# Attention scores as 32-row TensorE tiles instead of block-diagonal operands

## The chip, the cores and the metric

The kernel runs on one core of one Trainium2 chip. The metric is the device time of one execution in microseconds (us).

## What is computed

Eight sequences (x and a context, 128 tokens of 512 each) go through a cross attention with 16 heads and a gated feed-forward block, both with a residual sum:

```python
y = proj(...)                      # x @ W.T + bias, as (b, h=16, s=128, dk=8, m=4)
qh, kh, vh = interfere(...)        # y + 0.1 * amp * y @ interference, over m
scores = einsum('bhqdm,bhkdm->bhqkm', qh, kh) / sqrt(dk)
weights = softmax(scores, axis=3)  # over the 128 keys, for each m apart
out = einsum('bhqkm,bhkdm->bhqdm', weights, vh)
x = x + out.reshape(b, s, 512) @ Wo.T + bo
x = x + (silu(ln(x) @ Wg.T) * (ln(x) @ Wu.T)) @ Wd.T
```

`q` is projected from layernorm(x), `k` and `v` from the context. A score is thus a product over only dk = 8 numbers, and a head has M = 4 of them side by side.

## The kernel before

Everything is float32. For TensorE a value is split into a rounded part and a rest (`H` and `L`, type fp32r), and a product is the sum of H·H, H·L and L·H (`product`, L774: 12 matmuls of 512 columns for one [128, 512] result). For the scores these three PARTS are put below each other as contraction rows: 8 rows × 3 = 24 rows for each m, 96 for the four.

**Attention.** The program is one list of steps `g` with jobs placed on it by tables of numbers (`OPERANDS`, `RESULTS`, ...); each engine walks the same list in order. A step of the kernel before is one head (128 of them). In step g TensorE makes

- A: the scores [q, (m, k)] of head g (L804), `Qst` (96 rows) as weights against `Kbd`, the block-diagonal form of the keys. VectorE takes their negated maximum over k (`mx`, L642). Banks 0 and 1 of PSUM alternate by head.
- B, 12 heads later: the transposed scores [k, (m, q)] (L892), `Kst` against the block-diagonal `Qbd`, and on top of them a second matmul (L894) that adds the negated maximum, from `nmbd` and a selector. Banks 2 and 3 alternate. ScalarE takes exp into `PT` (L550).
- V, 14 heads later: the weights times the values, eight matmuls in four column tiles (L911), three heads to a region of banks 4 and 5; ScalarE copies a full region to `reg` (L559).

GpSimd builds the block-diagonal `Kbd` and `Qbd` by masks (`spread`, L421), four heads at a time.

**Jobs of a batch.** Beside the heads of batch b the operands of batch b+1 are made: `proj` (K, Q, V; bias added by VectorE into the one buffer `kq`, L689), `xT`, and `stack`: `kq` is transposed (L857), split by ScalarE (`kqH`, L450) and VectorE (`kqL`, L602), written by three DMAs into a scratch in DRAM (L332) and read back as 96 rows with one (L344). The results of batch b-1 follow: `norm_out`, `oT`, `out` (Wo and residual), `norm2`, `x2T`. The VectorE work between `out` and `x2T` is `xres`, `stats`, `mv`, `ve`, a power on GpSimd, `on` (L724 to L730). Jobs take turns on banks 6 and 7, so a job first waits until the one two before it has been read out (`BEFORE`). All DMAs are issued by SyncE (SP) in list order; the context of a batch (`cin`) is one of them, and `split_ctx` on ScalarE (`cH`) and VectorE (`cL`) waits for it.

**Feed-forward.** The last jobs are the first two `gate` and `up` blocks; then comes a loop over 22 blocks of `down`, `gate` and `up` (L925, L774) which TensorE runs without a pause.

## Time and profile before

| | us |
|---|---|
| time, median of 3 runs (lowest to highest) | 539.28 (538.07 to 539.7) |
| profiled execution: span from first to last instruction | 540.6 |
| PE busy in it | 509.9 (94%) |
| VectorE / ScalarE / GpSimd busy | 278.8 / 189.1 / 194.3 |
| mean granted TensorE clock | 0.987 |

The span of the profiled execution is its own time here; it is 0.25% above the median of the runs. A busy PE is not one at its peak: matmuls are pipelined, and the shares are averages over stages.

### The profile page before, as it was taken

The page shows a single profiled execution, that of the slowest core. Times are in us where ns is not written, and L with a number is a line of the kernel's source. Part 1 is how long each engine was busy: PE and PEld are TensorE (multiplying, and loading weights), DVE is VectorE, ACT ScalarE, POOL GpSimd, SP SyncE. Part 2 cuts the span into 40 slices and gives each one's busy share as a digit, 9 for nine tenths or more (in the row PEclk, how much of TensorE's full clock was granted, in tenths as well). Part 3 has the DMA queues.
Part 4 walks back from the last instruction along what each step waited for, and adds up shares of the span by engine and source line. Part 5 has one row for each costly group of instructions (what it writes and reads, how often), then busy time and mean ns, then how long its engine had stood idle before and what let it go on. Part 6 is the DMA issues. An engine that isn't in the chain of part 4 may idle for free.

```text
span 540.6 us, 7992 instructions
## 1 busy us (share of the span) xinstructions
PE 509.9 (94%) x2940; PEld 348.8 (65%) x2940; DVE 278.8 (52%) x495; ACT 189.1 (35%) x405; POOL 194.3 (36%) x287
## 2 busy tenths in 40 slices
PE   4787779999999999999999999999999999999997
PEld 4774446465565565565664645478888878888885
DVE  3664824665656575666656487344454424222223
ACT  2341324534444445334345366513333311111110
POOL 3017553754846657656746585200000000000000
PEclk9898989999999999999999999999999999999999
DMA  7363633614706617426327057407525004000002
GB/s 232 138 186 87 173 101 86 175 52 136 196 21 176 157 41 202 109 78 184 91 85 209 20 161 267 118 21 255 160 72 149 32 1 149 8 0 1 1 1 78
DMA packets 65830, 59.58 MB, mean 110 GB/s; under 512 B 4896, under 2 KB 54048, under 8 KB 64256
## 3 DMA queue, kind: packets, MB, share of 16 engines
q1 hardware_dynamic: 65792, 59.07, 38.1%
q8 instruction: 24, 0.39, 0.3%
q14 instruction: 14, 0.11, 0.1%
HBM read 38.09 MB, written 20.97 MB: 109 GB/s over the span
## 4 chain that ended last, share of the span: by engine, by line
PE 83%; issue 5%; DMA 5%; DVE 3%; ACT 2%; SPq 1%; POOL 1%; POOLq 0%; ACTq 0%
PE PS L774 37%; PE PS L925 11%; PE PS L894 9%; PE PS L804 8%; PE PS L911 7%; PE PS L892 5%; DMA Qst<-stack_scratch 2%; DMA stack_scratch<-kqL 2%; PE PS L866 1%; PE PS L857 1%; PE PS L822 1%; DMA bcol<-in_bv_dram 1%; ACT reg L559 1%; DVE WL L602 1%; PE PS L874 1%
## 5 line engine op out<-in xcount | busy, mean ns | idle before, releaser
L421 POOL TENSOR_SCALAR Qbd<-Qst,mask 96x512 fp32r<-96x512 f32 x128 | 92.4, 736 | 67.5 <-PE PS L894 67.5
L642 DVE TENSOR_REDUCE mx<-PS 128x4 f32<-128x512 f32 x128 | 87.0, 688 | 41.4 <-PE PS L804 39.0
L550 ACT ACTIVATE PT<-PS 128x512 f32<-128x512 f32 x128 | 76.3, 596 | 76.8 <-PE PS L894 75.0
L421 POOL TENSOR_SCALAR Kbd<-Kst,mask 96x512 fp32r<-96x512 f32 x128 | 89.0, 710 | 30.9 <-DMA Kst<-stack_scratch 25.3
L804 PE MATMUL PS<-Kbd,Qst 96*128 96x512 f32 x128 | 63.5, 500 | 8.7 <-DMA Qst<-stack_scratch 6.1
L894 PE MATMUL PS<-nmbd,sel 64*128 64x512 f32 x128 | 63.6, 497 | 0.0
L892 PE MATMUL PS<-Qbd,Kst 96*128 96x512 f32 x128 | 55.8, 436 | 0.0
L911 PE MATMUL PS<-PT,Vpad 128*32 128x128 f32 x1024 | 54.5, 286 | 0.2 <-ACT PT L550 0.2
L894 PEld LDWEIGHTS PS<-nmbd,sel 64*128 64x128 f32 x128 | 23.5, 184 | 39.4 <-issue 39.4
L626 DVE SCALAR_TENSOR_TENSOR hu<-th,PS 128x512 f32<-128x512 f32 (+1 forms) x22 | 15.1, 686 | 62.4 <-ACT th L471 62.4
L804 PEld LDWEIGHTS PS<-Kbd,Qst 96*128 96x128 f32 x128 | 23.9, 188 | 34.7 <-issue 16.0
L911 PEld LDWEIGHTS PS<-PT,Vpad 128*32 128x32 f32 x1024 | 20.3, 108 | 31.1 <-issue 29.2
L471 ACT ACTIVATE th<-PS 128x512 f32<-128x512 f32 (+1 forms) x22 | 13.1, 597 | 68.5 <-PE PS L774 66.0
L458 ACT ACTIVATE hH<-hf 128x512 fp32r<-128x512 f32 (+1 forms) x22 | 13.9, 632 | 63.0 <-DVE hf L631 63.0
L774 PE MATMUL PS<-x2H,uH 128*128 128x512 f32 (+1 forms) x88 | 34.4, 391 | 0.0
L774 PE MATMUL PS<-x2H,gH 128*128 128x512 f32 (+1 forms) x88 | 34.4, 391 | 0.0
L774 PE MATMUL PS<-x2H,gL 128*128 128x512 f32 (+1 forms) x88 | 34.3, 390 | 0.0
L774 PE MATMUL PS<-x2L,uH 128*128 128x512 f32 (+1 forms) x88 | 34.3, 390 | 0.0
L774 PE MATMUL PS<-x2H,uL 128*128 128x512 f32 (+1 forms) x88 | 34.3, 390 | 0.0
L774 PE MATMUL PS<-x2L,gH 128*128 128x512 f32 (+1 forms) x88 | 34.3, 389 | 0.0
L925 PE MATMUL PS<-dH,hH 128*128 128x512 f32 (+1 forms) x88 | 34.3, 389 | 0.0
L925 PE MATMUL PS<-dL,hH 128*128 128x512 f32 (+1 forms) x88 | 34.3, 389 | 0.0
(111 smaller groups left out, 841.4 us busy)
## 6 DMA issues: line engine op xcount, KB each, us to landing
stack_scratch<-kqH SPq DMA_DIRECT2D x32, 256.0 KB, 2.8
Kst<-stack_scratch SPq DMA_DIRECT2D x8, 768.0 KB, 5.3
Qst<-stack_scratch SPq DMA_DIRECT2D x8, 768.0 KB, 5.8
stack_scratch<-kqL SPq DMA_DIRECT2D x16, 256.0 KB, 3.0
fin<-in_WgT_dram SPq DMA_DIRECT2D x10, 256.0 KB, 3.3
fin<-in_WuT_dram SPq DMA_DIRECT2D x10, 256.0 KB, 3.8
fin<-in_WdT_dram SPq DMA_DIRECT2D x10, 256.0 KB, 4.0
xin<-in_x_dram SPq DMA_DIRECT2D x8, 256.0 KB, 2.9
```

Of the source, the lines that this page charges most:

```text
L421: pool.tensor_scalar(bd[q % 2][:, :, m, :], st[b % ring][:, GH * u:GH * u + GH, :].bitcast(F32), mask96[:, m:m + 1], 1.0, ALU.mult, ALU.mu ...
L458: act.activation(hH[n % 2][0:mj, :], hf[0:mj, :], ACT.Copy).then_inc(hH_ready, 1)
L471: act.activation(th[0:mj, :], PS[0:mj, n % 2, :], ACT.Tanh, scale=0.5).then_inc(th_ready, 1)
L550: act.activation(PT[e % PTN][:, :, :], PS[:, 2 + e % 2, :].rearrange("p (m t) -> p m t", m=M), ACT.Exp, scale=DK ** -0.5).then_inc(exp_rea ...
L626: dve.scalar_tensor_tensor(out=hu[0:mj, :], in0=th[0:mj, :], scalar=1.0, in1=PS[0:mj, n % 2, :], op0=ALU.add, op1=ALU.mult).then_inc(hu_re ...
L642: dve.tensor_reduce(mx[:, :, h], PS[:, g % 2, :].rearrange("p (m t) -> p m t", m=M), AX.X, ALU.max, negate=True).then_inc(max_ready, 1)
L774: last = pe.matmul(out_, lhs(l, i), rhs(r, i), start=(k == 0), stop=(k == 3 * n - 1))
L804: pe.matmul(PS[:, g % 2, :], Qst[b % 2][:, h, :], Kbd[g // GH % 2][:, h % GH].rearrange("p m t -> p (m t)"), start=True, stop=True).then_i ...
L892: pe.matmul(PS[:, 2 + e % 2, :], Kst[b % KST][:, h, :], Qbd[e // GH % 2][:, h % GH].rearrange("p m t -> p (m t)"), start=True, stop=False)
L894: pe.matmul(PS[:, 2 + e % 2, :], sel[:, h % HALF, :], nmbd[e // HALF % 2][:, :, :].rearrange("p m t -> p (m t)"), start=False, stop=True). ...
L911: last = pe.matmul(PS[32 * m:32 * m + 32, 4 + rg % 2, 0:S], Vpad[b % 2][:, h, m, :], PT[v % PTN][:, m, :], start=(i == 0), stop=(h == regi ...
L925: last = pe.matmul(PS[:, 4 + t, :], a[n % 2][0:mj, t * S:t * S + S], c[j][0:mj, :], start=(j == 0 and k == 0), stop=(j == FB - 1 and k == 2))
```

## The change

A step is now a pair of heads (64 of them), and the scores are made in tiles of 32 contraction rows. Each m has a slot of 32 partitions in `Kst` and `Qst` (24 rows used), and each tile is one matmul of 128 columns for one m and one head, on its own row group of TensorE (`tile_position=(r0, 0)`). A pair has 8 tiles of A in banks 0 and 1, and 8 of B in banks 2 and 3; these are no longer alternated, so the four banks hold one pair each of A and B. Since two row groups may not write one bank at a time, A and B are each made in two halves (m = 0 and 2, then 1 and 3), A's and B's in turns, with waits of TensorE on its own `a_half` and `b_half`.

There is no `Kbd`, `Qbd`, `nmbd`, selector or `spread`. The negated maximum is two more contraction rows of B: rows 24 and 25 of each slot of `Kst` are ones (set once), and those of `Qst` get the maxima by DMA from `nmT`, in four `shift` jobs a batch instead of two. A stack goes straight from SBUF to SBUF with 12 DMAs of 64 KB. B and exp follow five steps after A. On ScalarE the exps and the region copies now stand ahead of a step's jobs. V is made a whole region at a time. All job tables are written anew.

Of lines that are only removed (`spread`, the old B and V in TensorE's loop, the old stack DMAs) nothing is shown below.

```diff
-ROWS = M * PARTS * DK
+SLOT = 32
+RROWS = PARTS * DK
+SROWS = RROWS + 2
 PER = 3
 REG = -(-H // PER)
-LAG_B = 12
-LAG_V = LAG_B + 2
-HALF = H // 2
-KST = 3
-PTN = 3
+PAIRS = H // 2
+LAGP = 5
+GROUPS = H // 4
+RING = 3
+PTN = 4
...
+OPERANDS = dict(norm=-2, split_ctx=-1, proj_k=2, xT=2, stack_k=3, proj_q=4, stack_q=5, proj_v=6)
+
+RESULTS = dict(shift=(2, 4, 6, 8), norm_out_0=12, norm_out_1=14, oT=15, out=16, norm2=16, x2T=17)
+
+PREPARE = dict(weights_v=-4, proj_v=-3, bias_v=-4, split_wo=-4, biasT=-4, bias_out=-1)
+
+WEIGHTS = dict(load=57, split=(58, 60, 62))
+
+BLOCKS = dict(x2=-3, load=1, gate=(2, 3), up=(5, 7), split=10)
+
...
+def regions(g):
+
+    out = []
+    for r in range(REG):
+        b, over = divmod(g - LAGP - 1 - region_last(r) // 2, PAIRS)
+        if over == 0 and 0 <= b < B:
+            out.append((b, r))
+    return out
...
+                        r = b % RING
+                        st = (Kst, Qst)[w][r]
+                        if b < RING:
+                            sp.wait_ge(ones_set, min(b, 1) + (b == 2) + 1)
+                        else:
+
+                            sp.wait_ge(b_ready, PAIRS * (b - RING + 1))
                         for part, src in enumerate(((kqH, kqL, kqH), (kqH, kqH, kqL))[w]):
+                            for m in range(M):
+                                r0 = SLOT * m + DK * part
+                                sp.dma_start(st[r0:r0 + DK, :, :].bitcast(F32),
+                                             src[w][:, m, :].bitcast(F32)).then_inc(stack_in[w][r], 16)
+                    if j[0] == "shift":
+                        u = j[2]
+                        q = GROUPS * j[1] + u
+                        ended(sp, *j)
+                        for p in range(2):
+                            sp.dma_start(Qst[j[1] % RING][RROWS + p:P:SLOT, 4 * u:4 * u + 4, :].bitcast(F32),
+                                         nmT[q % 2][4 * M * p:4 * M * (p + 1), :].bitcast(F32)).then_inc(nm_in[q % 2], 16)
                     if j[0] == "oT":
...
             for g in steps:
+                e = g - LAGP
+                if 0 <= e < B * PAIRS:
+                    if e == 0:
+                        ended(act, "bias_out")
+                        act.wait_ge(wo_low, 1)
+                    act.wait_ge(b_ready, e + 1)
+                    since(act, v_ready, 2 * (e - PTN + 1))
+                    for k in range(2):
+                        act.activation(PT[e % PTN][:, k, :, :], PS[:, 2 + k, :].rearrange("p (c t) -> p c t", c=4),
+                                       ACT.Exp, scale=DK ** -0.5).then_inc(exp_ready, 1)
+                for b, r in regions(g):
+                    act.wait_ge(v_ready, H * b + region_last(r) + 1)
+                    if b:
+
+                        multiplied(act, "norm_out", b - 1, int(r >= RC))
+                    act.activation(reg[r][:, :], PS[:, 4 + (REG * b + r) % 2, 0:S], ACT.Copy).then_inc(reg_ready, 1)
                 for j in at.get(g, []):
                     b = j[-1]
...
                     if j[0] == "shift":
-                        _, b, half = j
-                        k = 2 * b + half
+                        q = GROUPS * j[1] + j[2]
                         multiplied(act, *j)
 
-                        since(act, b_ready, HALF * (k - 1))
-                        for m in range(M):
-                            last = act.activation(nmbd[k % 2][:, m, :], ps[0:64, 0:S], ACT.Copy,
-                                                  scale=mask64[:, m:m + 1])
-                        last.then_inc(act_done, 1)
+                        since(act, nm_in[q % 2], 32 * (q // 2))
+                        high(nmT[q % 2][:, :], ps[0:2 * M * 4, 0:S])
                     if j[0] == "oT":
...
-                if 0 <= g < B * H:
-                    b, h = divmod(g, H)
+                if 0 <= g < B * PAIRS:
+                    b, i = divmod(g, PAIRS)
                     dve.wait_ge(a_ready, g + 1)
-                    dve.tensor_reduce(mx[:, :, h], PS[:, g % 2, :].rearrange("p (m t) -> p m t", m=M),
-                                      AX.X, ALU.max, negate=True).then_inc(max_ready, 1)
+                    for k in range(2):
+                        dve.tensor_reduce(mx[:, 2 * k:2 * k + 2, 2 * i:2 * i + 2],
+                                          PS[:, k, :].rearrange("p (m h t) -> p m h t", m=2, h=2),
+                                          AX.X, ALU.max, negate=True).then_inc(max_ready, 1)
+                    if i % 2:
+                        q = g // 2
+                        mine = mx[:, :, 2 * i - 2:2 * i + 2]
+                        dve.wait_ge(max_ready, 2 * g + 2)
+                        if q:
+                            multiplied(dve, "shift", (q - 1) // GROUPS, (q - 1) % GROUPS)
+                        dve.tensor_copy(nm[:, 0, :, :], mine).then_inc(nm_ready, 1)
+                        dve.wait_ge(nm_ready, 2 * q + 1)
+                        dve.tensor_tensor(nm[:, 1, :, :], mine, nm[:, 0, :, :].bitcast(F32), ALU.subtract
+                                          ).then_inc(nm_ready, 1)
                 for j in at.get(g, []):
                     b = j[-1]
                     n = JOB.get(j)
...
+            def scores(g):
+                e = g - LAGP
+                first, second = 0 <= g < B * PAIRS, 0 <= e < B * PAIRS
+                if first:
+                    b, i = divmod(g, PAIRS)
+                    if i == 0:
+                        for w in range(2):
+                            pe.wait_ge(stack_in[w][b % RING], 16 * PARTS * M * (b // RING + 1))
+                    since(pe, max_ready, 2 * g)
+                if second:
+                    c, k = divmod(e, PAIRS)
+                    if k % 2 == 0:
+                        q = e // 2
+                        pe.wait_ge(nm_in[q % 2], 32 * (q // 2 + 1))
+                    since(pe, exp_ready, 2 * e)
+                for half in range(2):
+                    if first:
+                        Q, K = Qst[b % RING], Kst[b % RING]
+                        if half:
+                            pe.wait_ge(a_half, g + 1)
+                        for h in range(2):
+                            for bank in range(2):
+                                r0 = SLOT * (2 * bank + half)
+                                last = pe.matmul(PS[:, bank, (2 * half + h) * S:(2 * half + h + 1) * S],
+                                                 Q[r0:r0 + RROWS, 2 * i + h, :], K[r0:r0 + RROWS, 2 * i + h, :],
+                                                 start=True, stop=True, tile_position=(r0, 0))
+                        last.then_inc((a_half, a_ready)[half], 1)
+                    if second:
+                        Q, K = Qst[c % RING], Kst[c % RING]
+                        if half:
+                            pe.wait_ge(b_half, e + 1)
+                        for h in range(2):
+                            for bank in range(2):
+                                r0 = SLOT * (2 * bank + 1 - half)
+                                last = pe.matmul(PS[:, 2 + bank, (2 * (1 - half) + h) * S:(2 * (1 - half) + h + 1) * S],
+                                                 K[r0:r0 + SROWS, 2 * k + h, :], Q[r0:r0 + SROWS, 2 * k + h, :],
+                                                 start=True, stop=True, tile_position=(r0, 0))
+                        last.then_inc((b_half, b_ready)[half], 1)
+
             for g in steps:
-                if 0 <= g < B * H:
-                    b, h = divmod(g, H)
-                    if h == 0:
-                        pe.wait_ge(stack_in[QW][b % 2], 16 * (b // 2 + 1))
-                    if h % GH == 0:
-                        pe.wait_ge(bd_built[KW], M * (g // GH + 1))
-                    since(pe, max_ready, g - 1)
-                    pe.matmul(PS[:, g % 2, :], Qst[b % 2][:, h, :],
-                              Kbd[g // GH % 2][:, h % GH].rearrange("p m t -> p (m t)"),
-                              start=True, stop=True).then_inc(a_ready, 1)
+                scores(g)
+                for b, r in regions(g):
+                    rg = REG * b + r
+                    if r == 0:
+                        ended(pe, "proj", VW, b)
+                    if rg < 2:
+
+                        ended(pe, *order[max(n for n in range(first_jobs) if BANK[n] == 4 + rg)])
+                    since(pe, reg_ready, rg - 1)
+                    for h in range(PER * r, region_last(r) + 1):
+                        v = PAIRS * b + h // 2
+                        pe.wait_ge(exp_ready, 2 * v + 2)
+                        for m in range(M):
+                            last = pe.matmul(PS[32 * m:32 * m + 32, 4 + rg % 2, 0:S], Vpad[b % 2][:, h, m, :],
+                                             PT[v % PTN][:, m // 2, 2 * (m % 2) + h % 2, :],
+                                             start=(h % PER == 0), stop=(h == region_last(r)),
+                                             tile_position=(0, 32 * m))
+                        last.then_inc(v_ready, 1)
                 for j in at.get(g, []):
                     b = j[-1]
```

Three places of the order. The first is TensorE around `out` and `x2T`. Before, behind the last matmul of `out` (L774) single heads follow (L860 the maxima's transposes, L892 and L894 B, L911 V, L804 A, L857 `stack`):

```order
L774 MATMUL PS<-WH,oTL 128x512
L860 MATMUL PS<-ident,nm 64x128 [waits nm_ready,dve_done]
L892 MATMUL PS<-Qbd,Kst 128x512 [waits exp_ready]
L894 MATMUL PS<-nmbd,sel 128x512
L911 MATMUL PS<-PT,Vpad 32x128 [waits exp_ready]
L911 MATMUL PS<-PT,Vpad 32x128 x3
L804 MATMUL PS<-Kbd,Qst 128x512 [waits max_ready]
L857 MATMUL PS<-ident,kq 128x128 [waits dve_done]
L857 MATMUL PS<-ident,kq 128x128 x3
L892 MATMUL PS<-Qbd,Kst 128x512 [waits exp_ready]
L894 MATMUL PS<-nmbd,sel 128x512
```

Then three more heads and the twelve matmuls of `proj` Q come before `x2T` (L874).

After, behind the last matmul of `out` (L751) there is one pair's scores (L796 A, L807 B) and then `x2T` (L898), which waits for `norm2` on VectorE:

```order
L751 MATMUL PS<-WH,oTL 128x512
L796 MATMUL PS<-Kst,Qst 128x128 [waits exp_ready,nm_in0,max_ready]
L796 MATMUL PS<-Kst,Qst 128x128 x3
L807 MATMUL PS<-Qst,Kst 128x128 x4
L796 MATMUL PS<-Kst,Qst 128x128 [waits a_half]
L796 MATMUL PS<-Kst,Qst 128x128 x3
L807 MATMUL PS<-Qst,Kst 128x128 [waits b_half]
L807 MATMUL PS<-Qst,Kst 128x128 x3
L898 MATMUL PS<-ident,on 128x128 [waits x2n_ready,act_done]
L898 MATMUL PS<-ident,on 128x128 x3
L796 MATMUL PS<-Kst,Qst 128x128 [waits exp_ready,max_ready]
```

What moved: `x2T` now follows `out` at the distance of one pair's scores, and the next pair waits for both of VectorE's reductions and both exps.

The second is SP in a steady batch. Before, from the key stack to the context:

```order
L332 DMA stack_scratch<-kqH 128x4x128 [waits dve_done]
L332 DMA stack_scratch<-kqL 128x4x128
L332 DMA stack_scratch<-kqH 128x4x128
L344 DMA Kst<-stack_scratch 96x2048 [waits kbd_built,b_ready,stack_written0]
L357 DMA x_scratch<-oTH 512x1x128 [waits dve_done]
L357 DMA x_scratch<-oTL 512x1x128
L332 DMA stack_scratch<-kqH 128x4x128 [waits dve_done]
L332 DMA stack_scratch<-kqH 128x4x128
L332 DMA stack_scratch<-kqL 128x4x128
L344 DMA Qst<-stack_scratch 96x2048 [waits qbd_built,a_ready,stack_written1]
L323 DMA cin<-in_ctxT_dram 128x4x128 [waits low_ctx]
```

After, the same stretch, behind the first four of `Kst`'s twelve (L354 moves the maxima):

```order
L347 DMA Kst<-kqL 8x16x128 x4
L347 DMA Kst<-kqH 8x16x128 x4
L354 DMA Qst<-nmT 4x4x128 [waits act_done]
L354 DMA Qst<-nmT 4x4x128
L347 DMA Qst<-kqH 8x16x128 [waits b_ready,dve_done]
L347 DMA Qst<-kqH 8x16x128 x7
L347 DMA Qst<-kqL 8x16x128 x4
L354 DMA Qst<-nmT 4x4x128 [waits act_done]
L354 DMA Qst<-nmT 4x4x128
L360 DMA xres<-in_x_dram 128x512 [waits x1_written,x2n_ready]
L330 DMA cin<-in_ctxT_dram 128x4x128 [waits low_ctx]
```

What moved: `cin` of a batch stood behind the 8 stack DMAs and now stands behind 24, and the maxima of a batch go through the same queue.

The third is VectorE at the end of a batch, after the change (L621 reductions, L630 and L632 `nm`, L580 rests):

```order
L621 TENSOR_REDUCE mx<-PS 128x2x2 [waits a_ready]
L621 TENSOR_REDUCE mx<-PS 128x2x2
L630 CAST nm<-mx 128x16 [waits job_ready,max_ready]
L632 TENSOR_TENSOR nm<-mx,nm 128x16 [waits nm_ready]
L580 TENSOR_TENSOR oTL<-PS,oTH 128x512 [waits act_done]
L580 TENSOR_TENSOR cL<-cin,cH 128x512 [waits act_done]
L621 TENSOR_REDUCE mx<-PS 128x2x2 [waits a_ready]
L621 TENSOR_REDUCE mx<-PS 128x2x2
L710 TENSOR_TENSOR xres<-xres,bob 128x512 [waits xres_in]
L713 TENSOR_TENSOR xres<-PS,xres 128x512 [waits job_ready,resid]
```

Here the rest of the context, `cL`, stands ahead of the reductions of the next batch's first pair, for which TensorE's second pair waits.

## Rows read from the trace of the kernel before

In Rows 2 and 10 the columns are: start and end of the stretch and its length in us; then for PE, its weight loads (PEld), DVE, ACT and POOL the busy us and (x the number of instructions); the mean granted TensorE clock; the share of the DMA engines' time; GB/s.

**Rows 1.** The page: busy time and share of each engine

```profile
PE 509.9 (94%) x2940; PEld 348.8 (65%) x2940; DVE 278.8 (52%) x495; ACT 189.1 (35%) x405; POOL 194.3 (36%) x287
```

**Rows 2.** Busy time by stage: one batch, the attention's tail, the feed-forward loop

```profile
264.90:302.80 37.90, 37.58 (x256) 22.46 (x252) 23.29 (x43) 16.68 (x40) 22.78 (x34) 1.00 0.41 112
302.80:368.20 65.40, 62.76 (x440) 36.93 (x437) 38.33 (x69) 31.72 (x71) 29.23 (x39) 1.00 0.37 118
368.20:537.40 169.20, 169.11 (x745) 138.16 (x743) 61.36 (x94) 37.52 (x65) 0.00 (x0) 1.00 0.22 67
```

**Rows 3.** The chain in a steady batch: start us, us, what

```profile
203.75 2.75 PE PS L774 x12
...
208.61 0.43 PE PS L894
209.04 0.35 PE PS L911 x8
209.39 0.43 PE PS L804
210.06 0.43 PE PS L894
...
211.27 0.44 PE PS L857 x4
```

**Rows 4.** PE in order of time: start, us, instruction, idle before it

```profile
46.94 0.73 PE L804 MATMUL PS<-Kbd,Qst 96*128 96x512 f32 x2 [2.28 <-DMA Qst<-stack_scratch]
...
75.88 0.56 PE L804 MATMUL PS<-Kbd,Qst 96*128 96x512 f32 x1 [3.85 <-DMA Qst<-stack_scratch]
...
350.80 0.64 PE L911 MATMUL PS<-PT,Vpad 128*32 128x128 f32 x16
```

**Rows 5.** The costliest groups by line and shape: count, busy us, mean ns

```profile
L642 DVE TENSOR_REDUCE mx<-PS 128x4 f32<-128x512 f32 x128 | 87.0, 688 | 41.4 <-PE PS L804 39.0
L550 ACT ACTIVATE PT<-PS 128x512 f32<-128x512 f32 x128 | 76.3, 596 | 76.8 <-PE PS L894 75.0
L602 DVE TENSOR_TENSOR kqL<-PS,kqH 128x512 fp32r<-128x512 f32 x16 | 11.0, 686 | 3.0 <-ACT kqH L450 3.0
```

**Rows 6.** VectorE between out and x2T of one batch; out's last matmul starts at 337.36

```profile
337.36 0.40 PE L774 MATMUL PS<-WH,oTL 128*128 128x512 f32 x1
...
337.86 0.69 DVE L724 TENSOR_TENSOR xres<-PS,xres 128x512 f32<-128x512 f32 x1 [0.80 <-PE PS L860]
...
340.35 0.92 DVE L730 TENSOR_SCALAR on<-xres,mv,rstd 128x512 f32<-128x512 f32 x1 [0.67 <-POOL rstd L430]
```

**Rows 7.** SP: DMAs of one stack, issued one behind the other

```profile
240.56 0.38 SPq L332 DMA_DIRECT2D stack_scratch<-kqH  x1
240.98 0.51 SPq L332 DMA_DIRECT2D stack_scratch<-kqL  x1
241.53 0.56 SPq L332 DMA_DIRECT2D stack_scratch<-kqH  x1
```

**Rows 8.** The page: DMA issues, KB each, median us to landing

```profile
fin<-in_WgT_dram SPq DMA_DIRECT2D x10, 256.0 KB, 3.3
fin<-in_WdT_dram SPq DMA_DIRECT2D x10, 256.0 KB, 4.0
...
x_scratch<-xres SPq DMA_DIRECT2D x8, 256.0 KB, 2.1
```

**Rows 9.** The chain ahead of the first scores

```profile
36.11 5.39 DMA stack_scratch<-kqL
41.52 5.38 DMA Qst<-stack_scratch
```

**Rows 10.** Busy time and granted clock around two waits of PE, columns as Rows 2

```profile
46.90:56.00 9.10, 7.73 (x26) 5.07 (x26) 5.71 (x9) 1.82 (x3) 5.52 (x8) 0.81 0.06 15
56.00:66.00 10.00, 7.58 (x29) 4.80 (x29) 8.04 (x15) 2.31 (x6) 5.37 (x8) 1.00 0.67 180
66.00:75.90 9.90, 6.05 (x36) 3.61 (x36) 2.66 (x6) 1.92 (x5) 7.25 (x12) 1.00 0.69 181
75.90:85.00 9.10, 9.10 (x39) 5.78 (x39) 3.69 (x8) 2.56 (x5) 1.31 (x2) 0.62 0.00 0
```

More of the change, by code:

```diff
@@ L143, in build @@
             WH[w], WL[w] = sb(f"WH{w}", [P, KB, D], F32R), sb(f"WL{w}", [P, KB, D], F32R)
-        Kbd = [sb(f"Kbd{i}", [ROWS, GH, M, S], F32R) for i in range(2)]
-        Kst = [sb("Kst0", [ROWS, H, S], F32R)]
-        Qst = [sb("Qst0", [ROWS, H, S], F32R)]
+        Kst, Qst = [], []
+        for i in range(2):
+            Kst.append(sb(f"Kst{i}", [P, H, S], F32R))
+            Qst.append(sb(f"Qst{i}", [P, H, S], F32R))
         prep = ExitStack()
@@ L185, in build @@
         mx = sb("mx", [P, M, H])
[L186 to L187 removed]
+        nm = sb("nm", [P, 2, M, 4], F32R)
+        nmT = [sb(f"nmT{i}", [2 * M * 4, S], F32R) for i in range(2)]
         prep = ExitStack()
```

207 lines of the change are left out of this document (50 added, 157 removed).

## The prediction

> **What bounds the kernel now.** First the page: TensorE (PE) is busy for 94% of the span, VectorE for 52%, no other engine for more than 36% [rows 1]. By stage it is the same: in a steady batch PE works 37.58 of 37.90 us, in the attention's tail 62.76 of 65.40, in the feed-forward loop without a gap, while VectorE has 23.29 of 37.90 [rows 2]. So only a change of PE's own list, or a new wait of PE, moves the end. The chain in a batch shows what PE's time is made of [rows 3]: from one B to the next (L894, 208.61 to 210.06) a head takes 1.45 us, of which V takes 0.35. Sixteen heads are 23.2 us. The rest is jobs: a product of 12 matmuls is 2.75, a group of four transposes 0.44; four products, five groups and the region transposes give the other 14.7.
>
> **What goes.** The A and B matmuls of a head take 1.45 - 0.35 = 1.10 us, so 2.20 for a pair. GpSimd's masks go too, but no row of the chain waits for them in the steady state, so they count nothing. The feed-forward loop is untouched.
>
> **What a pair's scores (S) cost.** No row shows row tiles. Per half, each row group has two rounds of weights and 128 columns. The nearest row is V, whose column tiles overlap: 8 matmuls of 128 columns in two rounds take 0.35 us [rows 3]. With equal overlap a half is 0.3 to 0.4, so S is at least 0.9 with the `a_half` and `b_half` waits. The other end is the transposes, each with its own load of 128 weight columns: 0.44 / 4 = 0.11 a piece [rows 3], so 16 in a row are 1.8. I take 1.35, the middle: the loads overlap, but two of PE's round trips through a semaphore are paid. (The Trainium skill, "TensorEngine Tiling (Array Packing)", Restrictions, says that different row tiles can't access one PSUM bank simultaneously, which is why the halves exist. Its Key Properties add that changing the tiling mode drains TensorE; by that rule the new switches between row tiles, column tiles and the full array are paid too, and S is nearer its upper end.) V of a whole region: one head is 0.43 busy, two are 0.64 [rows 4], so three 0.9.
>
> PE's list of a batch is then 8 S + 5 regions of 0.9 + 0.3 + 14.7 = 30.3 us against 37.9: 7.6 us saved a batch, if nothing waits. I think that nearly all of it is lost to waits, for these reasons.
>
> **A batch, followed through.** The four score banks are now single: the next pair's A waits for both reductions of this one (2 x 0.65) and its B for both exps (2 x 0.6) [rows 5]. On VectorE and ScalarE these stand in one queue with the jobs' work. From step 5's start (0), with 0.2 for PE's result to reach a reader (in rows 6 the last matmul starts at 337.36, streams some 0.23, and `xres` starts at 337.86):
> - Step 5: S, V 1.2, `stack` Q 0.45 = 3.0; `kqH` to 3.8; `kqL` (0.69) [rows 5] to 4.55. Then SP issues 12 DMAs. In a burst they start 0.42 to 0.55 apart [rows 7]; I take 0.5, so 6.0, and a landing like that of the 256 KB store, 2.1 [rows 8]. The stack is there at 12.8. PE, with step 6 (S + 0.1 for the maxima's transpose + `proj` V 2.75 + 0.3 for two region transposes = 4.5) and step 7 (S + V 0.9 + `oT` 0.45 = 2.7), would be ready at 10.2: **PE idles 2.6 us**. The old route took longer, 5.39 + 5.38 [rows 9], but `stack` Q stood at head 8 of 16 and now stands at pair 5 of 8.
> - `cin` comes behind the stack and three small DMAs: issued at 12.05, landed 3.3 later (as a weight block of the same shape) [rows 8], 15.35; `cH` and `cL` to 16.8. `cL` is ahead of the reductions in VectorE's list, so step 1 starts at 18.1, against 17.9 by PE (12.8 + S + 0.9 + 0.1 + `out` 2.75). If `cin` takes 1 us more, the batch does too.
> - Step 1: VectorE does `xres` twice, `stats`, `mv`, `ve`, the power and `on`, 3.7 us (from 337.86 to the end of `on` is 3.0 by its usual 0.55, and the first `xres` 0.7) [rows 6], to 21.8. `x2T` waits for that with only S in front: **PE idles 2.3**. VectorE's reductions follow, to 23.1: 0.85 more.
> - Step 2 is PE's own: 1.35 + 0.9 + 0.1 + 2.75 + 0.45 = 5.55, to 28.65. Step 3: `xTH`, `xTL` and then the reductions, 2.85, to 31.5. Step 4: `proj` Q takes the bank of the maxima's transposes, which ScalarE reads only behind the pair's exps (1.35 + 0.15 + 1.2 + 0.3 = 3.0), then 2.75: to 37.25.
>
> The period is 37.25 us against 37.9. So six steady batches give (227.0 - 223.5) = -3.4. Before them, the first scores come some 1.9 earlier than 46.94 [rows 4], since PE's preparations now end last; and the first batch takes 29.4, where 28.94 passed between the first two rows of rows 4: together -1.5. GpSimd's setting of the ones lies in this lead-in, before anything waits for it.
>
> **The tail.** The weight blocks are loaded at step 57 and split at 58. SP gets to them after `x2T` of step 57; issue and landing (4.0 for the last) [rows 8] hold ScalarE and VectorE until 19.2 us after step 56, and PE idles 5.8 (14.7 to 20.5). Then steps 60 to 63 take 3.5, 2.8, 2.6 and 3.1, each set by VectorE or the exps with the other two splits between them; steps 64 and 65 with `out` and `x2T` 8.6, the two `gate` steps 9.0, and from there to the loop 19.3 for `norm_out`, two `up`, `oT`, `out` and `x2T` in a row, of which PE waits some 8. The last `x2T` no longer has an `up` block (2.75) behind it that covers its splitting. With 20.5 for steps 56 to 59 that is 69.4, and 1.0 for handovers: 70.4 us from step 56 to the loop, against 65.4 [rows 2]: +5.0. Sum so far: -3.4 - 1.5 + 5.0 = +0.1.
>
> **The clock.** PE at 61% busy with a wait of 3.85 us before 75.88 was followed by a stretch at a mean clock of 0.62, and the wait of 2.28 before 46.94 by one of 0.81 [rows 4, 10]. In full speed that is (1 - 0.62) x 9.1 = 3.5 us and 1.7 us. Now each batch has 5.8 us of waits within 13. I expect the lower of PE's two levels (1.2 instead of 2.4 GHz) for a while in most batches, at 1.7 where dense work follows (steps 0 and 2); a part is hidden behind VectorE, so 1.0 a batch for seven, and nothing extra for the tail: +7. (The Trainium skill, "TensorE: Matmul & The Clock Gate", warns of the same: waits between bursts of matmuls throttle PE's clock.) **Forecast: 539.3 + 0.1 + 7 = 546 us.** The sum is made against the profiled 540.6, which is 0.25% above the median; I apply it to the median.
>
> **Rivals.**
> 1. *The clock stays up* (waits shorter than I think, or the tiles count as work): 539 to 541. For it: the stretch from 56 to 66 us, with PE at 76% and waits of about 1 us, kept 1.00 [rows 10]. Chance 0.09.
> 2. *Faster: the transfers are cheap.* One mechanism: an SP issue of 0.38 instead of 0.5, like the first in a burst [rows 7]. The stack comes 1.4 earlier and `cin` 1.8, step 1 is set by PE at 16.5, `x2T` comes at 19.8 and step 2 at 21.1, and the period is 35.25: 6 x 2.65 = 16 less than before, so 539.3 - 16 - 1.5 + 5 = 527 without the clock's loss and 534 with it. With the clock's 7 it decides below about 0.45. With S = 0.9 as well the period is 34.1, in all 518 to 525. For it: the new DMAs have a quarter of the rows of the old ones. Chance 0.34.
> 3. *Tiles one behind the other*, S = 1.8: period 38.7, +1.45 for each of six batches, +6 in the first batch and tail: 554, with the clock 561. For it: the transposes; against it: V's overlap. Chance 0.12.
> 4. *The change does not do what it says*, PE's list doesn't shrink: S would have to be 2.2 a pair. Only as the far end of the third.
>
> The forecast's own chance is 0.45, from 541 to 556. The range reaches from the faster case's cheap issues to the serial tiles': 521 to 564. About 0.3% is what tells a change from none here. Slower: the forecast and the third, and a part of the first, 0.58; same 0.08; faster 0.34.
>
> **What the profile after would show.** Right: PE's share falls to some 85%; PE's longest waits are at the first scores of a batch for `Qst` or `Kst`'s DMA (2 to 3 us, seven times) and at `x2T` for `on` (about 2 us); a clock under 1.00 in the batches; SP issuing 12 DMAs in about 6 us; one wait of 5 to 6 us near the first weight blocks. S is read from the distance of a step's first L796 to its V or job: 0.9 to 1.8. Wrong: if the DMAs are issued in 4 to 5 us, if `cin` lands before ScalarE wants it, or if the clock stays at 1.00, the time is under 540; if matmuls of 128 columns cost more than a quarter of 512, or the transfers into 8 partitions land much later than 2.1 us, it is over 556.

## The result and the profile after

The changed kernel takes **678.2 us** (median of 4 runs, 674.8 to 684.6) against 539.5 (538.1 to 542.7) beside it: ratio 1.256, 95% interval 1.248 to 1.265. It is slower by 139 us, far outside the forecast's 521 to 564. The profiled execution has a span of 673.0 us and a mean granted clock of 0.807. Here and below a time is the median of all runs of a kernel, while a ratio with its 95% interval is of its fast runs alone.

The page, the line that answers to [rows 1], and the mean clock in 40 slices:

```profile
PE 485.8 (72%) x3596; PEld 372.1 (55%) x3596; DVE 268.9 (40%) x523; ACT 176.5 (26%) x373; POOL 19.0 (3%) x34
...
PEclk9985956956957876875785885657979999999999
```

TensorE's share falls from 94 to 72%, and its busy time by only 24 us though its list got shorter. No other engine took over: VectorE is at 40%. So PE waits. One batch, from first scores to first scores; then the tail from the last batch's first scores to the loop, and the loop with the end (columns as in [rows 2]):

```profile
256.10:311.05 54.95, 35.31 (x334) 25.58 (x335) 22.75 (x48) 15.06 (x35) 1.10 (x2) 0.72 0.46 59
```

```profile
417.70:498.80 81.10, 59.35 (x521) 43.26 (x521) 36.70 (x75) 28.79 (x63) 1.64 (x3) 0.71 0.31 96
498.80:673.00 174.20, 170.90 (x744) 139.51 (x744) 60.42 (x92) 35.94 (x63) 0.00 (x0) 0.99 0.22 70
```

A batch takes 54.95 us for 37.90 and the tail 81.1 for 65.4; the loop is all but untouched (174.2 to the end of the span, against 540.6 - 368.2 = 172.4). Where PE waited, over the whole span (line waited at, what released it: us in total, times, longest):

```profile
PE PS L796 <- issue: 95.8, 13, 10.0
PE PS L796 <- DMA Qst<-kqL: 23.5, 2, 12.5
PE PS L898 <- DVE on L719: 19.9, 8, 3.3
```

L796 is the first scores' matmul, L898 the transposes of `x2T`. "issue" names no releaser: these are waits whose last semaphore the profile doesn't tell. SP's own list shows what was late. SP from 225 us on (start, us, what, how many):

```profile
227.25 2.65 SPq L347 DMA_DIRECT2D Kst<-kqH  x4
229.95 2.58 SPq L347 DMA_DIRECT2D Kst<-kqL  x4
232.57 2.58 SPq L347 DMA_DIRECT2D Kst<-kqH  x4
235.20 1.16 SPq L354 DMA_DIRECT2D Qst<-nmT  x2
236.46 6.62 SPq L347 DMA_DIRECT2D Qst<-kqH  x8
243.12 4.38 SPq L347 DMA_DIRECT2D Qst<-kqL  x4
247.54 1.65 SPq L354 DMA_DIRECT2D Qst<-nmT  x2
```

and PE's rows that follow a wait:

```profile
244.85 0.47 PE L796 MATMUL PS<-Kst,Qst 24*128 24x128 f32 x2 [5.46 <-issue]
...
256.13 0.47 PE L796 MATMUL PS<-Kst,Qst 24*128 24x128 f32 x2 [7.30 <-issue]
```

K's 12 transfers are issued 0.65 us apart, Q's 0.83 and then 1.1. I read this as a queue that is full and holds SP back; with other rows written (below) Q's stay at 0.65 as well. The maxima's rows, issued by 236.36, release PE only at 244.85 (by elimination: the exps and reductions that this pair also waits for had ended by 236.7); Q's stack, whose last issue ends at 247.50, only at 256.13, 8.6 us later, where the 256 KB stores of [rows 8] take 2.1. Between 229 and 256 us the queue moves a batch's two stacks, 24 x 64 KB = 1.57 MB, at some 57 GB/s.

Around it the clock:

```profile
225.00:237.00 12.00, 10.34 (x123) 7.22 (x114) 8.84 (x19) 5.85 (x15) 0.00 (x0) 1.00 0.49 65
237.00:250.00 13.00, 6.33 (x55) 4.41 (x53) 3.51 (x11) 2.68 (x7) 0.55 (x1) 0.73 0.66 62
250.00:262.00 12.00, 5.82 (x48) 4.52 (x49) 2.68 (x5) 2.15 (x5) 0.00 (x0) 0.50 0.45 68
```

After the wait of 5.5 us the clock is at its lower level, 1.2 GHz. What did work as told are the score tiles: a step's scores (chain of a step at full clock; L796 and L807 are first and second scores) take 0.93 us from 231.55 to 232.48, the forecast's lower bound of 0.9:

```profile
231.55 0.26 PE PS L796 x2
...
232.31 0.06 PE PS L807 x2
232.36 0.05 PE PS L796 x2
232.41 0.06 PE PS L807 x2
232.48 1.01 PE PS L826 x32
```

**Where the 132 us between the two spans lie**, by the first scores of each batch (46.94, 75.88, ..., 302.81 before; 54.12, 102.36, ..., 417.76 after): lead-in +7.2, with a wait of 12.5 for the first Q stack; first batch 48.24 for 28.94, +19.3; six batches of 52.6 for 37.8, +88.5; tail +15.7, loop and end +1.8.

Three theories were set against each other. **Theory 1**: a transfer onto 8 adjacent partitions is slow, so that a batch's stacks fill the queue. **Theory 2**: their number and what SP pays for each. **Theory 3**: the single score banks and the new order of waits.

### The profile page after: what moved, and what is told of

The parts are those of the page before. It is cut to its first block, busy times and chain, and to the rows that moved or that the text cites. A ratio compares the mean times of both kernels' runs of the same rounds, so it can differ in the third digit from the quotient of the medians.

```text
span 673.0 us, 9154 instructions
## 1 busy us (share of the span) xinstructions
PE 485.8 (72%) x3596; PEld 372.1 (55%) x3596; DVE 268.9 (40%) x523; ACT 176.5 (26%) x373; POOL 19.0 (3%) x34
## 4 chain that ended last, share of the span: by engine, by line
PE 59%; issue 20%; DVE 7%; SPq 5%; DMA 5%; ACT 3%; POOL 1%; POOLq 0%; ACTq 0%; DVEq 0%
PE PS L751 31%; PE PS L914 9%; PE PS L796 7%; PE PS L826 6%; SPq L347 4%; DVE mx L621 2%; DMA Qst<-kqL 2%; DMA cin<-in_ctxT_dram 1%; ACT PT L477 1%; PE PS L894 1%; PE PS L846 1%; PE PS L807 1%; DVE stats L593 1%; PE PS L898 1%; PE PS L884 1%
## 5 line engine op out<-in xcount | busy, mean ns | idle before, releaser
L796 PE MATMUL PS<-Kst,Qst 24*128 24x128 f32 x512 | 70.2, 360 | 139.9 <-issue 95.8
L796 PEld LDWEIGHTS PS<-Kst,Qst 24*128 24x128 f32 x512 | 50.0, 238 | 170.1 <-issue 134.3
L621 DVE TENSOR_REDUCE mx<-PS 128x4 f32<-128x512 f32 x128 | 82.2, 684 | 81.5 <-PE PS L796 80.9
L477 ACT ACTIVATE PT<-PS 128x512 f32<-128x512 f32 x128 | 69.3, 594 | 153.5 <-PE PS L807 153.5
L807 PE MATMUL PS<-Qst,Kst 26*128 26x128 f32 x512 | 69.3, 356 | 0.3
L807 PEld LDWEIGHTS PS<-Qst,Kst 26*128 26x128 f32 x512 | 48.7, 234 | 2.6 <-issue 1.6
L826 PEld LDWEIGHTS PS<-PT,Vpad 128*32 128x32 f32 x1024 | 35.7, 143 | 6.0 <-ACT PT L477 0.3
L751 PE MATMUL PS<-x2H,gH 128*128 128x512 f32 (+1 forms) x88 | 35.1, 399 | 0.0
L751 PE MATMUL PS<-x2L,gH 128*128 128x512 f32 (+1 forms) x88 | 34.8, 395 | 0.0
L914 PE MATMUL PS<-dH,hL 128*128 128x512 f32 (+1 forms) x88 | 34.7, 395 | 0.0
L751 PE MATMUL PS<-x2H,gL 128*128 128x512 f32 (+1 forms) x88 | 34.7, 395 | 0.0
L751 PE MATMUL PS<-x2H,uH 128*128 128x512 f32 (+1 forms) x88 | 34.5, 392 | 0.0
L751 PE MATMUL PS<-WH,cH 128*128 128x512 f32 x64 | 31.0, 485 | 4.7 <-ACT nmT L441 2.4
L751 PE MATMUL PS<-x2H,uL 128*128 128x512 f32 (+1 forms) x88 | 34.3, 390 | 0.0
L751 PE MATMUL PS<-x2L,uH 128*128 128x512 f32 (+1 forms) x88 | 34.3, 390 | 0.0
L580 DVE TENSOR_TENSOR cL<-cin,cH 128x512 fp32r<-128x512 f32 x8 | 5.5, 691 | 68.0 <-ACT cH L441 68.0
```

The costliest lines, as they stand in the source:

```text
L477: act.activation(PT[e % PTN][:, k, :, :], PS[:, 2 + k, :].rearrange("p (c t) -> p c t", c=4), ACT.Exp, scale=DK ** -0.5).then_inc(exp_read ...
L621: dve.tensor_reduce(mx[:, 2 * k:2 * k + 2, 2 * i:2 * i + 2], PS[:, k, :].rearrange("p (m h t) -> p m h t", m=2, h=2), AX.X, ALU.max, negat ...
L751: last = pe.matmul(out_, lhs(l, i), rhs(r, i), start=(k == 0), stop=(k == 3 * n - 1))
L796: last = pe.matmul(PS[:, bank, (2 * half + h) * S:(2 * half + h + 1) * S], Q[r0:r0 + RROWS, 2 * i + h, :], K[r0:r0 + RROWS, 2 * i + h, :], ...
L807: last = pe.matmul(PS[:, 2 + bank, (2 * (1 - half) + h) * S:(2 * (1 - half) + h + 1) * S], K[r0:r0 + SROWS, 2 * k + h, :], Q[r0:r0 + SROWS ...
L826: last = pe.matmul(PS[32 * m:32 * m + 32, 4 + rg % 2, 0:S], Vpad[b % 2][:, h, m, :], PT[v % PTN][:, m // 2, 2 * (m % 2) + h % 2, :], start ...
```

## The experiments

### Transfers alone

A kernel of nothing but transfers, in groups; the first three differ only in the slice (written out here):

```diff
+sp.dma_start(dst[i][32*m + 8*part : 32*m + 8*part + 8, :, :], src[:, m, :])   # adjacent
+sp.dma_start(dst[i][32*m + part : 32*m + 24 : 3, :, :], src[:, m, :])         # every third
+sp.dma_start(dst[i][32*m + part : 32*m + 32 : 4, :, :], src[:, m, :])         # every fourth
```

> A kernel that does nothing but transfers, in groups of 24 or fewer on SP's queue, each group drained before the next. Its output is not the reference's (it writes a copy of an input tile). Groups: the changed kernel's 24 stack transfers of a batch, 64 KB each, SBUF to SBUF, onto 8 adjacent partitions; the same 24 onto every third partition of 24; the same onto every fourth of 32; the 24 with a quarter of the bytes (16 KB); the 24 from DRAM onto 8 adjacent partitions; 8 transfers of 64 KB onto 32 adjacent partitions; then the kernel before's way, 6 writes of 256 KB to DRAM and 2 reads of 768 KB onto 96 partitions. Theory 1 (the partitions written set the rate): the first group takes 24 to 30 us, as in the changed kernel (1.5 MB at some 57 GB/s); every third partition takes half of that or less, every fourth no more than every third (down to the issue of 24 x 0.5 = 12 us); the quarter takes the issue alone, some 12 us; the group from DRAM is as slow as the first, 24 us or more. Theory 2 (number of transfers and what each costs to issue): every group of 24 takes the same, whichever partitions and however many bytes: 12 to 16 us if an issue is 0.5 to 0.65 us. If SBUF as the source is what is slow, the group from DRAM takes under 15 us.

Each group from its first issue to the next group's (stretch and length, POOL, clock, DMA share, GB/s), in the order of the expectation:

```profile
5.56:35.50 29.94, 0.00 (x0) 1.00 0.56 53
35.62:52.70 17.08, 0.00 (x0) 1.00 0.34 92
52.84:69.90 17.06, 0.00 (x0) 1.00 0.34 92
69.95:88.60 18.65, 0.00 (x0) 1.00 0.08 22
88.65:114.20 25.55, 0.00 (x0) 1.00 0.54 62
114.28:120.90 6.62, 0.00 (x0) 1.00 0.27 79
120.99:127.90 6.91, 0.00 (x0) 1.00 0.80 228
127.91:136.40 8.49, 0.00 (x0) 1.00 0.74 185
```

The same bytes in as many transfers take 29.9 us onto adjacent partitions and 17.1 onto every third or fourth, from DRAM 25.6, so it is the partitions written and not the source. The spread groups take 57% of the first, a little over the half that I had allowed, since the other groups show Theory 2's part: SP's issues start some 0.65 us apart, a quarter of the bytes is no cheaper (18.65, where I had expected 12), and 17 us is about 24 x 0.65 and a landing. The old way, six writes and two reads, takes 15.4 us for the same stacks with 8 issues. By the Trainium skill, "SBUF — State Buffer", Door 1: The DMA port swizzle, four adjacent partitions share a port and a DMA's rate goes by the ports that it reaches. Eight adjacent rows are then 2 of 16 ports; an estimate from the page's figure per port, 27.2 GB/s, is 54 GB/s, and the trace's 53 agrees.

### One line: which rows a part writes

```diff
-                                r0 = SLOT * m + DK * part
-                                sp.dma_start(st[r0:r0 + DK, :, :].bitcast(F32),
+                                sp.dma_start(st[SLOT * m + part:SLOT * m + RROWS:PARTS, :, :].bitcast(F32),
```

> The changed kernel with one line changed: a transfer of a stack writes every third partition of the 24 of its m in place of 8 adjacent ones (rows of d and of the three parts are interleaved, in K's stack as in Q's, so the sum over them is the same). Number, bytes, order and issue of the transfers stay. Theory 1 (eight adjacent partitions are what is slow): as in the kernel that did nothing but transfers, 24 of them take 17 us in place of 30, so the waits for maxima and context block go and those for the Q stack shrink; the time falls to that of the quarter of the bytes (592.5), 580 to 605 us. Theory 2 (number of issues and bytes, whichever partitions): unchanged, 665 to 690. Theory 3 (tiles and their order): unchanged too.

Measured: **580.6 us** (579.0 to 584.1), 1.074 of before (1.069 to 1.080). One line, with the number of transfers, bytes and order kept, gives back 98 of the 139 us. Theory 1 stands; by Theory 2 or 3 nothing should have moved. The other 41 us are not explained by it. First scores now come at 44.28 (lead-in -2.7 against before), and six batches take 40.5 each. PE's waits:

```profile
PE PS L795 <- DMA Qst<-kqL: 32.9, 8, 4.6
PE PS L795 <- DVE mx L620: 20.1, 20, 6.2
PE PS L897 <- DVE on L718: 19.9, 8, 3.3
```

The unnamed waits are gone; Q's stack is still 4.5 us late in each batch. SP there:

```profile
230.47 5.28 SPq L346 DMA_DIRECT2D Qst<-kqH  x8
235.79 2.58 SPq L346 DMA_DIRECT2D Qst<-kqL  x4
```

Twelve issues take 7.9 us, and one batch earlier the last of them ends at 197.38 and PE goes on at 199.18, 1.8 later.

### A quarter of the bytes

```diff
-                                sp.dma_start(st[r0:r0 + DK, :, :].bitcast(F32),
-                                             src[w][:, m, :].bitcast(F32)).then_inc(stack_in[w][r], 16)
+                                sp.dma_start(st[r0:r0 + DK, 0:H // 4, :].bitcast(F32),
+                                             src[w][0:P // 4, m, :].bitcast(F32)).then_inc(stack_in[w][r], 16)
```

> The changed kernel with as many stack transfers, in the same order and onto the same partitions, but each carries heads 0 to 3 alone (16 KB in place of 64 KB); the other heads' rows are zeros, so this leaves out three quarters of the scores' operands, not any instruction. Theory 1: the bytes go down to a quarter, a batch's stacks take 7 us of the queue in place of 27, and the waits for maxima, Q stack and context block go: 535 to 575 us. Theory 2 (the number of issues): unchanged within 2%, 665 to 690. Theory 3 (tiles and order of waits): also unchanged, 665 to 690.

Measured: 592.5 us (587.4 to 594.3), ratio 1.098 (1.092 to 1.105). That is 17 us above Theory 1's range (535 to 575) and far below that of the other two (665 to 690): bytes onto these partitions counted, and what is left is not bytes. In its trace PE still waits 41.6 us for Q's stack (8 times), whose 12 issues remain.

### Through DRAM again, tiles kept

```diff
+                            sp.dma_start(own[:, part].rearrange("m d h t -> (d h) m t"), ...)
+                        sp.wait_ge(stack_written[w], 16 * PARTS * (b + 1))
+                        for m in range(M):
+                            sp.dma_start(st[SLOT * m:SLOT * m + RROWS, :, :]..., own[m]...)
```

> The changed kernel with the stacks taken through a DRAM scratch again (3 writes of 256 KB, a wait for them, 4 reads of 24 rows), with its score tiles, banks and order of steps kept. Theory 1 (transfers onto 8 adjacent partitions take about 13 us a stack, so that maxima, Q stack and context block come late): those waits go, and most of the loss with them, 540 to 590 us. Theory 2 (SP's issues, 24 a batch at 0.65 us and more): 10 issues a batch fewer, 8 x 10 x 0.65 = 52 us less, but two waits of SP for the writes more: 625 to 660. Theory 3 (score tiles and their order of waits are what costs, not the stacks): 660 us or more.

Measured: 602.2 us (600.9 to 602.9), ratio 1.115 (1.110 to 1.120), above Theory 1's 540 to 590 and below the other two. What is late is now the way itself; its chain for one Q stack:

```profile
245.63 4.30 DMA stack_scratch<-kqL
...
251.11 6.47 DMA Qst<-stack_scratch
```

and PE waits 51.7 us in all for it (8 times). So without the slow transfers some 60 us of the loss stay: something besides the partitions, here the length of the way through DRAM.

### The kernel before with the transfers alone

```diff
-                            sp.dma_start(own[:, part].rearrange("m d h t -> (d h) m t"), ...)
-                        sp.wait_ge(stack_written[w], 16 * PARTS * (b + 1))
+                            for m in range(M):
+                                r0 = PARTS * DK * m + DK * part
+                                sp.dma_start(st[r0:r0 + DK, :, :]..., src[w][:, m, :]...)
```

> The kernel before with one part of the change alone: the stacks move SBUF to SBUF in 12 transfers of 64 KB each onto 8 adjacent partitions; block-diagonal operands, scores and order as before. Theory 1: 2 x 12 transfers at about 1.1 us each keep the queue busy 27 us of a period of 37.9, the Q stack (13 us) and the context block land late: slower, 560 to 640. Theory 2: issue cost alone, SP has 24 issues for 8, some 8 to 11 us more a batch in an engine that mostly waits: 540 to 560. Theory 3 (the loss is in the tiles and the order): within 1% of before, 534 to 545.

Measured: 569.4 us (568.6 to 571.5), ratio 1.055 (1.050 to 1.060): the transfers alone cost the old kernel 29 us, and PE waits 28.3 us for `Qst` (6 times, up to 12.3) where its trace before had 6.1. This is in Theory 1's range (560 to 640) alone. It loses far less than the changed kernel; the likely reason, not tested apart, is that `stack` Q stands 8 of 16 heads ahead of its use there.

### An earlier order, then x2 a step later

```diff
-OPERANDS = dict(norm=-2, split_ctx=-1, proj_k=2, xT=2, stack_k=3, proj_q=4, stack_q=5, proj_v=6)
+OPERANDS = dict(norm=-2, split_ctx=-1, proj_k=0, xT=1, stack_k=1, proj_q=2, stack_q=3, proj_v=6)
...
                         sp.dma_start(xin[:, :], x[b + 1]).then_inc(x_in, 16)
+                        sp.wait_ge(low_ctx, b + 1)
+                        sp.dma_start(cin[:, :, :], ctxT[b + 1].rearrange("(k p) t -> p k t", p=P)).then_inc(c_in, 16)
```

Left out are the lines of the old request for the context block, which go.

> As the run with every third partition, with the stacks begun earlier: K's projection at step 0 of a batch (was 2), its stack at 1 (3), x transposed at 1 (2), Q's projection at 2 (4) and its stack at 3 (5), and SP asks for the next batch's context block right after the block of x, as soon as the block before is split. What is left of the loss is, in this theory, lead: from Q's projection to the first score that needs its stack there are 4 steps, and the way through 12 issues of 0.65 us and the landing is longer by some 6.5 us a batch. Then 8 x 6.5 = 52 us go, and part of what TensorE's lower clock costs: 505 to 550 us. Rival: TensorE's own work in the new form at the lower clock is what is left (another wait takes the place of the one removed, the clock stays at 0.75 to 0.85): 570 to 605.

Measured: 554.3 us (550.7 to 556.2), ratio 1.024 (1.018 to 1.031): 26 us of the 52 hoped for, between the two expectations. The wait for the Q stack is all but gone (2.7 us, once); 17.0 us for the maxima's rows (`Qst<-nmT`, 7 times) took its place.

```diff
-        place(t + RESULTS["x2T"], "x2T", b)
+        place(t + RESULTS["x2T"] + (b < B - 1), "x2T", b)
```

> As the run before it, with the transposition of x2 one step later in all batches but the last (step 18 for 17), where TensorE waited 2.4 to 3.3 us a batch for the normalised rows. If that wait is on the path: 7 x 2.4 = 17 us less than the run before it, and the clock up another step, 490 to 530 us. If another wait (maxima, exps) takes its place: within 1% of the run before it.

Measured: 539.9 us (533.5 to 546.0), 14 us less, where the wait alone was to give 17; it is 10 us above the range given (490 to 530), and the mean clock rose only from 0.873 to 0.889. The ratio is 0.995 (0.991 to 0.999): with these three edits the changed kernel is level with the one before.

The same order with the stacks through DRAM:

> The early order and the later x2 of the run before it, with the stacks taken through DRAM scratch (3 writes of 256 KB, a wait, 4 reads of 24 rows). If only the lead counted, both ways are hidden now and the times agree within 1%. If SP's list is what is late (it waits for the writes to land with maxima, context and x behind it), this one is slower by 5 us or more; if the 24 issues of 0.65 us are, faster by 5 us or more.

Measured: 553.2 us (548.3 to 563.9), ratio 1.020 (1.013 to 1.026): some 13 us slower than the same order with direct transfers, the second case. Ten fewer issues a batch do not pay for SP's waits for the writes and the longer way; these two were not told apart.

### The early order with adjacent partitions

The one line of the rows undone again in the kernel of 539.9 us.

> The changed kernel, its transfers onto 8 adjacent partitions kept, with the early order and x2 one step later (so the run of 539.9 us with its one line of partitions undone). Theory 1: 24 transfers take 30 us of the queue in every batch, nearly the whole period, so more lead only moves the wait: maxima and x wait behind them; 600 to 650 us. Rival: with lead enough the slow transfers are hidden, 540 to 560.

Measured: 649.2 us (646.9 to 656.7), ratio 1.201 (1.196 to 1.206). More lead is worth 29 us with slow transfers and does not hide them (waits of the profiled run, 656.7 us):

```profile
PE PS L794 <- DMA Qst<-nmT: 65.2, 8, 11.0
PE PS L794 <- issue: 25.4, 7, 6.5
PE PS L794 <- DMA Qst<-kqL: 16.0, 1, 16.0
```

### The maxima's transfers past the stacks'

In the trace of the 539.9 us kernel SP's issues stand in the chain: the maxima's transfers are issued behind K's twelve. ScalarE had written these maxima (`nmT`) by 199.21; SP issues them at 205.89.

```profile
205.23 0.61 SPq L344
...
205.89 0.57 SPq L351
...
206.50 1.70 DMA Qst<-nmT
...
208.30 0.33 PE PS L793 x2
```

The landing takes 1.70 us; the 6.7 us before the issue are spent behind SP's list. Two ways past it:

```diff
                         high(nmT[q % 2][:, :], ps[0:2 * M * 4, 0:S])
+                        ended(act, *j)
+                        for p in range(2):
+                            act.dma_start(Qst[j[1] % RING][RROWS + p:P:SLOT, 4 * j[2]:4 * j[2] + 4, :].bitcast(F32),
+                                          nmT[q % 2][4 * M * p:4 * M * (p + 1), :].bitcast(F32)).then_inc(nm_in[q % 2], 16)
```

The same two transfers go from SP's list.

> The run with every third partition, the early order and x2 one step later (539.9 us), with the two transfers of the maxima's rows issued by ScalarE, which writes them, in place of SP, where up to 12 issues of 0.65 us of a stack stand ahead of them. In the trace of that run TensorE waits for these rows 15.4 us in all (8 times, up to 2.8). If SP's list is what makes them late, 12 to 25 us go (the clock rises too): 515 to 530. If ScalarE's 64 issues of some 0.6 us delay its exps as much (38 us in all, between exps that TensorE's second scores wait for): unchanged or slower, 537 to 560.

Measured: **519.0 us** (514.9 to 526.1), ratio 0.959 (0.953 to 0.964): faster than both kernels. The other way, all stack transfers on GpSimd's queue:

> The same run (539.9 us) with the 24 stack transfers of a batch issued by GpSimd's queue in place of SP's; maxima, x, context and x2 stay on SP. If SP's list makes the maxima's rows late: 515 to 530, as when these are moved. If GpSimd issues such transfers much slower than 0.65 us, K's and Q's stacks come late in their place (each us of it costs 24 a batch and TensorE waits for the Q stack): 540 or more.

Measured: 525.7 us (516.0 to 526.6), ratio 0.957 (0.952 to 0.962), the same within the intervals. Both fit SP's list as what made the rows late. Each also moves some transfers to another queue, so by themselves they don't tell list from queue; the trace does, with 6.7 us before the issue and 1.70 after it.

### The clock

```diff
+                    if PAIRS <= g < PAIRS * (B - 1) and i in (2, 3):
+                        pe.wait_ge(exp_ready, 2 * e)
+                        for _ in range(4):
+                            pe.matmul(PS[:, 2, :], WH[0][:, 0, 0:P], WH[0][:, 0, :], start=True, stop=True)
                     since(pe, max_ready, 2 * g)
```

> The run with the maxima's transfers issued by ScalarE (519.0 us), with 4 idle products of 512 columns added at the start of steps 2 and 3 of six batches (48 in all; they write a bank that the step's scores then overwrite, so the result is the same), just where TensorE waits for maxima in the trace of that run (0.5 us before the scores at 190.24, with the clock at 0.50 from there to 200.5 and the 12 products of a projection 4.9 us in place of 3.06). If the clock itself costs: it stays up in that stretch, a product block is back at 3.1 and the scores at 0.93 a pair, some 3.5 us a batch less against 1 to 2 us of added work that no wait hides: 500 to 514 us. If the time is set by the waits and the clock only follows them: 4 x 0.26 x 2 x 6 = 12 us of work, part of it hidden, 520 to 531. It tells too whether the clock falls in another place instead, with the time unchanged.

Measured: 521.9 us (519.1 to 523.7), ratio 0.966 (0.962 to 0.970). A stretch of a batch of the 519.0 us kernel (stretch and length, PE busy, clock, DMA share, GB/s):

```profile
122.00:124.00 2.00, 1.96 (x32) 0.50 0.94 256
...
130.00:132.00 2.00, 2.00 (x6) 0.50 0.39 101
```

and of this one:

```profile
124.00:126.00 2.00, 1.41 (x24) 1.00 1.00 257
126.00:128.00 2.00, 1.64 (x47) 1.00 0.42 112
130.00:132.00 2.00, 2.00 (x7) 0.62 0.31 82
```

The clock stays at 1.00 where it was 0.50, and falls one wait later, for a shorter time; in the next batch it does not fall at all. The added products took 13.6 us of PE (48 of them). PE was busy for 465.4 us in all, so 451.8 without them, for 457.8 in the 519.0 us kernel: the same work ran 6.0 us shorter at the higher clock, and another 2.6 us went into idle time (57.2 us of the span without the added products, 54.6 with them). What is left is the 5.0 us by which the span grew. The clock thus does cost something of its own, but filling does not win: the time is in the second expectation's range (520 to 531), and the first (500 to 514) is missed.

## Why the prediction was wrong

**The step that failed** is in the batch followed through: "SP issues 12 DMAs ... I take 0.5, so 6.0, and a landing like that of the 256 KB store, 2.1." In the trace `kqL` of Q ends at 235.43 (VectorE's row starts at 234.74 and takes 0.69) and the stack is there at 256.1: **20.7 us for 8.25**, the issues 11.0 and the landing 8.6. I had named the case at the end ("the transfers into 8 partitions land much later than 2.1 us") but gave it no price, no rival and no chance. With every third partition the landing is 1.8 us, near what I had put, so the borrowed row fits a transfer onto spread rows. The row was of a store to DRAM, and nothing in the trace before wrote 8 rows of SBUF. This step is the largest but not the only one: with its one line undone the profiled span is 577.2 where my sum, on the span, gives 547.7. Of these 29.5 us the six batches have 13.5 (40.5 each for 38.25 with the clock's 1.0), the first batch 4.5 and the tail 10.6.

**The issue** is 0.65 us and not 0.5 with an idle queue, 12 in 7.9 us. My faster rival, an issue of 0.38 with a chance of 0.34, was further off still: fewer bytes do not make an issue cheaper.

**What was queued behind.** I had followed `cin` behind the stack, but not the maxima's rows behind K's stack. This wait, 5.46 us at 244.85, is in no step of mine; taking the maxima out of SP's list is worth 21 us (539.9 to 519.0) even with quick transfers.

**S** was 0.93 for 1.35, the low bound. What I had left out is a small price where the form of the matmuls changes:

```profile
228.48 3.06 PE PS L751 x12
...
233.49 0.59 PE PS L881 x4
```

```profile
231.15 0.40 PE L751 MATMUL PS<-WH,xTL 128*128 128x512 f32 x1
231.48 0.33 PE L796 MATMUL PS<-Kst,Qst 24*128 24x128 f32 x2
```

A product takes 3.06 us and four transposes 0.59, for 2.75 and 0.44 in [rows 3], and the first score tile starts 0.33 us behind the product's last matmul, where the next matmul started 0.23 behind it in the kernel before. By an estimate from these rows (4 x 0.31 + 5 x 0.15) that is at most some 2 us a batch, and my sum, with jobs of 14.7 as before, had nothing for it. The Trainium skill, "TensorEngine Tiling (Array Packing)", Key Properties, says that a change of the tiling mode drains TensorE. The trace agrees that such a change costs something, but it is far too little to bring S near its upper end of 1.8; no run tells a drain from the loading of weights.

PE's list of a batch, 30.3 by my sum, is at most 29.3 (the 334 instructions of a batch in the 519.0 us kernel at a clock of 0.95):

```profile
235.54:267.91 32.37, 29.31 (x334) 21.26 (x335) 20.96 (x44) 13.23 (x35) 0.55 (x1) 0.95 0.32 88
```

**The waits that were right**: `x2T` waits for `on` 2.3 (2.36 at 267.37; 19.9 in 8 times, up to 3.3), and the 5.8 at the weight blocks (6.55 at 442.25). `cin` was not: it landed 9.0 us after its issue in the median for my 3.3 (3.1 with every third partition), and even so it set nothing in the batch from 256.10, where the reductions behind `cL` end at 260.08 and TensorE is busy with `out` until 264.1.

**The clock** was put at 1.0 us a batch and nothing in the tail. In the batch from 256.10 PE is busy 35.31 us for a list of 29.3: 6.0, and 33.46 us in the batch from 363.44: 4.2. The batch's 54.95 us are thus 29.3 of list, 6.0 of clock and 19.6 of waits, where I had 30.3, 1.0 and some 6.

**The tail**: +5.0 forecast. It is 81.1 us for the 70.4 of my sum, and 81.0 with every third partition too, so the slow transfers are not its cause:

```profile
322.00:403.00 81.00, 59.23 (x521) 43.28 (x521) 36.40 (x75) 28.60 (x62) 1.64 (x3) 0.71 0.32 99
```

PE's waits in it are 21 us, where the 5.8 and 8 that I had named make 14, and its clock is 0.71, for which I had taken nothing. How the 10.7 us split between the two is not shown.

**What the loss is made of**, each by its run: rows adjacent -98 (678.2 to 580.6), K, Q and context block too late -26 (to 554.3), x2 a step too early -14 (to 539.9), maxima behind the stacks -21 (to 519.0); by the ratios 99, 27, 16 and 20. The order matters: with adjacent rows the second and third together are worth 29, not 41. Open stays how the rest of the clock's loss splits between its waits; one run filled two of them.

## What to carry to other kernels

Ask of a new transfer onto which partitions it writes, before how many bytes: eight adjacent ones cost 98 us here, more than the 7.6 us a batch that the shorter list was to save, and eight spread out land 1.8 us after the last issue. Then write out the issuing engine's list with the measured price of an issue, and look at the small transfers that stand behind a burst: another engine's queue may be all they need. A borrowed duration holds for a transfer of the same kind: where the row is of another (a store to DRAM), the other case wants a price and a chance of its own. A shorter list on the bound engine is worth what its waits leave; here it became worth 21 us only after four of them were taken away.

## What the runs showed of the hardware

- 64 KB onto 8 adjacent partitions, 24 times: 29.9 us (53 GB/s); onto every third or fourth: 17.1, bounded by the issue.
- An SP issue of such a transfer took 0.607 us in the median of 72, from SBUF to SBUF (in the kernels four in a row took 2.58, so 0.65 from start to start); with 16 KB instead of 64 it took 0.664, from DRAM 0.650. On GpSimd's queue the median was 0.597.
- Two rounds of 24-row and 26-row tiles on four row groups, 16 matmuls of 128 columns with two handovers, take 0.93 us at full clock and 1.43 at the lower (PE's rows 256.13 to 257.56).
- The first of these tiles starts 0.33 us behind the start of a 512-column matmul of the full array at full clock, where the next full-array matmul starts 0.23 behind.
